# First keys over 256 tokens at a time, and the stores of rotated high parts on ScalarE's queue

## What was changed

The keys of batch 0 are computed over 256 tokens, in the second and fourth slot, instead of 128 in each; the transposes of tile 1 and tile 3 come at the end of the slot before theirs. The transposes of batch 1 start six slots later. The two stores of each rotated high part are issued by ScalarE one slot after it made that part. Further in the plan: distances between turns, sums of the context and the base product are set anew, the last normalisation chains of batch 1 are divided between VectorE and GpSimd, and in the last norm the low part is made before the token sum, with the bank handed on after the sum.

```diff
@@ -43,6 +43,7 @@
...
 LATE_TURN_US = 5.0
+LATE_SUM_US = 3.0
 TOKENS_LAG = 1
...
@@ -51,7 +52,7 @@
...
 TERMS = 3
-CHAINS_ON_VECTOR = ((1, 0), (2, 1), (3, 1))
+CHAINS_ON_VECTOR = [(which, b, t) for which, b in ((1, 0), (2, 1)) for t in range(NT)] + [(3, 1, 1), (3, 1, 3)]
 EARLY_LAGS = 2.0, 3.5, 4.5, 6.0, 9.5
...
@@ -81,11 +82,13 @@
...
         v = self.add("v", 0, 0, self.TILES, KD, VW, 2)
-        ks = [self.add("k", 0, c, self.TILES, KD, P, 4) for c in range(2)]
+        ks = [self.add("k", 0, c, [0, 1], KD, P, 4) for c in range(2)]
+        self.token_ends = [0]
         for t in range(NT):
-            for g in [v] + ks:
-                self.add_tile(g, t)
-        self.token_steps = len(self.steps) // NT
+            self.add_tile(v, t)
+            for g in ks if t % 2 else []:
+                self.add_tile(g, t // 2)
+            self.token_ends.append(len(self.steps))
         for g in range(NKV):
...
@@ -206,11 +209,11 @@
...
         for t in range(NT):
-            self.note_steps(t, range(self.token_steps * t, self.token_steps * (t + 1)))
+            self.note_steps(t, range(*self.token_ends[t:t + 2]))
             self.at.append(now)
             self.due(t, now, False)
-            now += 7.0
-        s, credit = self.token_steps * NT, 0.0
+            now += 9.0 if t % 2 else 4.0
+        s, credit = self.token_ends[NT], 0.0
         self.first_norms()
...
@@ -323,12 +326,12 @@
...
             for half in range(2):
-                at = NT + 2 + 8 * t + 4 * half
+                at = NT + 8 + 8 * t + 4 * half
                 self.note("turn", at, (1, 1, t, half))
...
     def due_norms(self, j, now, unit):
-        if self.sums and self.past(j, ("centre", self.sums[0][2]), 1, now, 0.6):
+        if self.sums and self.past(j, ("centre", self.sums[0][2]), 1, now, 0.6 if unit else LATE_SUM_US):
             b, nb, p = self.sums[0]
...
@@ -398,9 +401,11 @@
...
 
+        if unit and (j - self.first_unit_slot - PV_LAG) % (NT * GROUP) == NT * GROUP - 1:
+            return False
         if other or not self.turned:
             return True
-        return self.past(j, self.turned[-1], 3 if unit else 1, now, 2.0)
+        return self.past(j, self.turned[-1], 2 if unit else 1, now, 2.6)
 
...
@@ -417,7 +422,7 @@
...
         if g.kind == "base":
-            return self.past(j, ("tokens", 3, g.b, n, k // 4), 1, now, 0.8)
+            return self.past(j, ("tokens", 3, g.b, n, k // 4), 2 if self.units_in(j) else 1, now, 1.6)
         if g.kind == "down":
...
@@ -668,9 +673,9 @@
...
 
-            order = [(1, 0), (1, 1), (2, 0), (3, 0), (2, 1), (3, 1)]
-            mine = (which, b) in CHAINS_ON_VECTOR
-            return NT * sum((o in CHAINS_ON_VECTOR) == mine for o in order[:order.index((which, b))]) + t
+            order = [(w, c, n) for w, c in ((1, 0), (1, 1), (2, 0), (3, 0), (2, 1), (3, 1)) for n in range(NT)]
+            mine = (which, b, t) in CHAINS_ON_VECTOR
+            return sum((o in CHAINS_ON_VECTOR) == mine for o in order[:order.index((which, b, t))])
 
...
@@ -754,10 +759,6 @@
...
                 low = 1 if plan.ropes[m][0] == "k" else 2
-                e.wait_ge(a_rhi, m + 1)
-                for term in range(TERMS):
-                    if term != low:
-                        engine.dma_start(rope_dram[m, term], r["high"].bitcast(F32)).then_inc(done, 16)
                 e.wait_ge(g_rlo, m + 1)
...
@@ -879,7 +880,7 @@
...
                 elif which == 3:
-                    e.wait_ge(v_xt, low_no(3, 1, t - 1, half) + 1)
+                    e.wait_ge(v_sums, sums_no(1, t - 1, half) + 1)
                 elif which == 2:
...
@@ -891,8 +892,8 @@
...
                 last.then_inc(t_xt, 1)
-                if not own and which != 2:
-                    misc_free.append((v_xt, low_no(which, b, t, half) + 1))
+                if not own and which == 3:
+                    misc_free.append((v_sums, sums_no(b, t, half) + 1))
                 elif not own and half:
...
@@ -978,8 +979,10 @@
...
 
-                if g.kind == "v" or g.kind == "k" and g.b == 0:
+                if g.kind == "v":
                     e.wait_ge(v_xt, low_no(1, g.b, n, k // 4) + 1)
+                elif g.kind == "k" and g.b == 0:
+                    e.wait_ge(v_xt, low_no(1, 0, 2 * n + 1, k // 4) + 1)
                 elif g.kind in ("q", "k"):
...
@@ -998,7 +1001,7 @@
...
                 if g.kind in ("q", "k"):
-                    cols = m if g.b == 0 and g.kind == "k" else slice(0, S)
+                    cols = slice(2 * n * P, 2 * (n + 1) * P) if g.b == 0 and g.kind == "k" else slice(0, S)
                     hi, lo = act_t[NORM_T[g.b]][:, 0, k, cols], act_t[NORM_T[g.b]][:, 1, k, cols]
...
@@ -1015,7 +1018,7 @@
...
                 if g.kind == "k" and g.b == 0:
-                    dst = score_bank[g.nb][:, n * P:(n + 1) * P]
+                    dst = score_bank[g.nb][:, 2 * n * P:2 * (n + 1) * P]
                 else:
...
@@ -1041,12 +1044,15 @@
...
                 for s in range(first, end):
-                    if j < NT - 1 and s == first + plan.token_steps // 2:
+                    if j == 1 and s == first + 2 * KD:
                         for half in range(2):
...
                     step(s)
+                if j in (0, 2):
+                    for half in range(2):
+                        turn_tokens(1, 0, j + 1, half)
                 if 0 <= u - PV_LAG < UNITS and (u - PV_LAG) % GROUP == GROUP - 1:
...
@@ -1078,7 +1084,7 @@
...
                 src, dst = residual[b][:, t, :], xnorm[:, t % 2, :]
-                e.wait_ge(v_norm if (which, b) in CHAINS_ON_VECTOR else g_norm, norm_no(which, b, t) + 1)
+                e.wait_ge(v_norm if (which, b, t) in CHAINS_ON_VECTOR else g_norm, norm_no(which, b, t) + 1)
                 if which == 1:
...
@@ -1100,6 +1106,13 @@
...
                 engine.activation(r["high"], r["raw"], ACT.Copy).then_inc(a_rhi, 1)
+
+            def put_high(m):
+                r, low = rope_space(m), 1 if plan.ropes[m][0] == "k" else 2
+                e.wait_ge(a_rhi, m + 1)
+                for term in range(TERMS):
+                    if term != low:
+                        engine.dma_start(rope_dram[m, term], r["high"].bitcast(F32)).then_inc(d_roped[m % ROPE_SLOTS], 16)
 
...
@@ -1191,6 +1204,8 @@
...
                     take_out_inverse(gi)
+                for m in rope_high_at.get(j - 1, ()):
+                    put_high(m)
                 for m in rope_high_at.get(j, ()):
...
@@ -1307,7 +1322,7 @@
...
                     wait_ln()
-                    if (which, b) not in CHAINS_ON_VECTOR:
+                    if (which, b, t) not in CHAINS_ON_VECTOR:
                         engine.bn_aggr(mean_var[:, t, :], stats[:, t, :, :]).then_inc(v_stats, 1)
...
@@ -1323,11 +1338,11 @@
...
                 e.wait_ge(a_xt, turned_no(which, b, t, half) + 1)
+                engine.tensor_tensor(lo, src, hi.bitcast(F32), ALU.subtract).then_inc(v_xt, 1)
                 if which == 3:
...
                     engine.tensor_reduce(tok_sum[:, t, 4 * half:4 * half + 4], src, AX_X, ALU.add).then_inc(v_sums, 1)
-                engine.tensor_tensor(lo, src, hi.bitcast(F32), ALU.subtract).then_inc(v_xt, 1)
 
...
@@ -1563,7 +1578,7 @@
...
             def norm_chain(which, b, t):
-                if (which, b) in CHAINS_ON_VECTOR:
+                if (which, b, t) in CHAINS_ON_VECTOR:
                     return
```

## The computation

```python
x = x + attn(layernorm(x), w_qkv, b_qkv, w_o, b_o)       # 32 heads of 32, 8 key/value heads, rotary, causal
x = x + matmul(fake_quant(layernorm(x)), fake_quant(ctx))  # ctx (2, 1024, 1024), 8 bits
x = x + ffn(layernorm(x), W_org, lora_down, lora_up, lora_keys, Wq)
# ffn: x @ W_org.T + sum over 8 experts of softmax(mean(x) @ Wq.T @ keys.T / sqrt(128)) * (x @ down @ up)
```

## The kernel as it stood

| what | value |
|---|---|
| median of three runs | 755.93 us |
| profiled execution, its own time / its span | 755.29 us / 753.5 us |
| PE busy | 682.1 us (91%) |
| DVE, ACT, POOL busy | 437.3, 423.4, 291.9 us |
| chain that ended last: PE / DVE / ACT / POOL / DMA | 64 / 13 / 8 / 6 / 4% |
| PE waits, longest groups: first normalised tokens; low weights of POOL; q_stack from rope_dram | 9.5, 8.5, 4.9 us |

### One profiled run, no edit

How to read it: one execution, slowest core, us unless ns; L and a number is a source line. 1 busy time by engine, 2 the same in 40 slices (tenths; PEclk the granted TensorE clock), 3 DMA queues, 4 the chain that set the end, 5 groups by cost and what they waited for, 6 DMA issues and landing times.

```text
span 753.5 us, 12965 instructions
## 1 busy us (share of the span) xinstructions
PE 682.1 (91%) x4608; PEld 546.9 (73%) x4608; DVE 437.3 (58%) x1167; ACT 423.4 (56%) x1025; POOL 291.9 (39%) x340
## 2 busy tenths in 40 slices
PE   4999699999999899998888687998999696799998
PEld 4997577798777678786656575676787474688886
DVE  5685478776877536566868655243336779831112
ACT  4235387878787757698785755563314772412320
POOL 2066754534443444464304601418414022425520
PEclk9999799999999999999999799999999897999999
DMA  7605755562445724325452220406225361423102
GB/s 241 226 30 184 238 175 170 169 192 84 137 124 179 220 53 127 109 72 165 150 149 60 97 68 2 139 1 223 67 80 191 112 202 49 141 70 112 43 15 98
DMA packets 43824, 93.49 MB, mean 124 GB/s; under 512 B 5488, under 2 KB 5872, under 8 KB 42224
## 3 DMA queue, kind: packets, MB, share of 16 engines
q1 hardware_dynamic: 40176, 76.94, 30.8%
q0 software_dynamic: 3584, 15.73, 8.5%
HBM read 72.72 MB, written 19.92 MB: 123 GB/s over the span
## 4 chain that ended last, share of the span: by engine, by line
PE 64%; DVE 13%; ACT 8%; POOL 6%; issue 5%; DMA 4%; DVEq 0%; ACTq 0%
PE dense L1026 40%; PE probt L920 7%; PE score L908 5%; PE pv L935 5%; PE score L1026 3%; POOL w_lo L1575 3%; DVE stats L1307 2%; ACT prob_all L1110 2%; PE probt L892 1%; ACT stage L1066 1%; ACT w_hi L1070 1%; DMA stage<-in_w_o 1%; DVE prob_all L1356 1%; PE misc L944 1%; DVE ln_s L831 1%
## 5 line engine op out<-in xcount | busy, mean ns | idle before, releaser
L1026 PE MATMUL dense<-w_hi,act_t 128*128 128x512 f32 (+1 forms) x684 | 229.0, 397 | 18.5 <-POOL w_lo L1575 5.9
L1263 DVE CUSTOM_DVE_ANT_0 prob_all<-score,mask_sb 128x128 f32<-128x128 f32 (+3 forms) x256 | 123.2, 487 | 130.0 <-PE score L908 128.1
L1575 POOL TENSOR_TENSOR w_lo<-stage,w_hi 128x512 fp32r<-128x512 f32 x85 | 111.5, 1319 | 216.3 <-ACT w_hi L1070 216.2
L1110 ACT ACTIVATE prob_all<-prob_all,neg_max 128x128 f32<-128x128 f32 (+3 forms) x256 | 142.8, 558 | 44.6 <-DVE neg_max L1263 43.4
L1026 PEld LDWEIGHTS dense<-w_hi,act_t 128*128 128x128 f32 x684 | 130.6, 196 | 44.6 <-issue 8.0
L1026 PE MATMUL dense<-act_t,w_hi 128*128 128x512 f32 x408 | 140.3, 426 | 4.3 <-POOL w_lo L1575 2.6
L1026 PE MATMUL dense<-w_lo,act_t 128*128 128x512 f32 (+1 forms) x372 | 136.6, 388 | 1.6 <-ACT w_lo L1075 1.4
L920 PE MATMUL probt<-ident_sb,prob_all 128*128 128x128 f32 x640 | 113.8, 277 | 4.6 <-ACT prob_all L1119 4.0
L908 PE MATMUL score<-k_stack,q_stack 96*128 96x128 f32 (+3 forms) x256 | 90.7, 359 | 7.5 <-DMA q_stack<-rope_dram 4.9
L1119 ACT ACTIVATE prob_all<-probt 128x128 f32<-128x128 f32 (+3 forms) x160 | 68.7, 429 | 50.9 <-PE probt L920 50.3
L1070 ACT ACTIVATE w_hi<-stage 128x512 fp32r<-128x512 f32 x117 | 71.3, 622 | 44.1 <-PE dense L1026 30.7
(11 more groups left out here) (156 smaller groups left out, 895.6 us busy)
## 6 DMA issues: line engine op xcount, KB each, us to landing
q_stack<-rope_dram POOLq DMA_DIRECT2D x16, 768.0 KB, 7.6
stage<-in_w_qk SPq DMA_DIRECT2D x40, 256.0 KB, 2.9
rope_dram<-act_t SPq DMA_DIRECT2D x40, 256.0 KB, 3.2
stage<-in_w_o SPq DMA_DIRECT2D x32, 256.0 KB, 2.9
stage<-in_ctx_kv SPq DMA_DIRECT2D x24, 256.0 KB, 3.0
stage<-in_w_org SPq DMA_DIRECT2D x24, 256.0 KB, 2.8
xres<-in_x SPq DMA_DIRECT2D x8, 512.0 KB, 6.4
prob_all<-in_x SPq DMA_DIRECT2D x8, 512.0 KB, 6.1
```

The costliest lines, as they stand in the source:

```text
L1026: last = engine.matmul(dst, lhs, rhs, start=(k == 0 and c == 0), stop=(k == g.kts - 1 and c == len(pairs) - 1))
L1110: engine.activation(prob[:, u % P_SLOTS, 0:length], prob[:, u % P_SLOTS, 0:length], ACT.Exp, bias=neg_max[:, m:m + 1], scale=-1.0, accum_o ...
L1263: engine.tensor_tensor_reduce(prob[:, u % P_SLOTS, 0:length], score_bank[u % 2][:, 0:length], mask_sb[:, S - length:S], -1.0, HIGHEST, ALU ...
L1575: engine.tensor_tensor(slot_lo(p, 0, NW), raw_of(p), slot_hi(p, 0, NW).bitcast(F32), ALU.subtract).then_inc(g_piece, 1)
```

## Timing with the edit

The edit saved 3.0% of the run time.

| | before | after |
|---|---|---|
| device time, median | 754.84 us (753.02 to 756.32) | 732.38 us (731.82 to 733.15) |
| ratio | | 0.9704, 95% interval 0.9676 to 0.9732 |
| span of the profiled execution | 753.5 us | 731.1 us |

The forecast was 749.4 us with a range of 744 to 755. The way was right, but the gain is 22 us and not 6.5.

What follows compares the result with a forecast made beforehand. It took TensorE to bound the first four slots and later attention, with VectorE busy 33.4 of 40 us from 600 to 640 us. Sum: 755.9 - 4.0 - 1.0 - 1.5 = 749.4 us, range 744 to 755 us.

Steps and rivals of the forecast that it cites:

- danger of some 6 us: Plan's wider distances, above all at the base product: might open later gaps of some 6 us, giving 758 us.
- later attention is bound by TensorE and passes the gain on: Attention after the start: TensorE sets the pace there, so time gained earlier is kept; no size of its own.
- First keys, minus 4 us: First four slots: 9.3 us of TensorE work removed, part idled away; first keys end near 46.2 instead of 50.3 us.
- prices of the matmuls: First keys: four tiles cost 21.0 us, as 96 matmuls of 256 columns 11.7 us; 24 such matmuls take 2.93 us.
- the waits for the second and fourth tile: First four slots: TensorE idles some 3.0 us for the second tile's tokens and 2.3 us for the fourth's.
- rotation and attention would follow: After the first keys: rotation and attention start sooner too, following the 4 us gained.
- the way to the other side: Strongest counter-case: first stacks and weights arrive no sooner, DMA nearly full, and wider distances open gaps; 758 us.
- High parts stored sooner, minus 1 us: From 75 to 90 us: issuing high parts earlier and moving batch 1's transposes may give another 1 us.
- Chains on GpSimd, minus 1.5 us: From 600 to 640 us, VectorE busy 33.4 of 40 us: two chains of about 2.4 us moved give about 1.5 us.

## Afterwards

### Why the prediction was wrong

**The main cause was priced at nothing.** The 22 us do not come from the first keys or from the stores. A kernel with all of the change but those two took 731.5 us, ratio 0.970 (0.966 to 0.974), the same as the whole change. The largest part comes from two distances in the plan: the halves of batch 0's last norm are transposed two slots apart instead of three (and not in the slot where the inverse sums are transposed), and the base product (x @ W_org.T) starts two slots after its tokens instead of one. With these two alone the kernel took 739.0 us, ratio 0.979 (0.975 to 0.983), 15.8 of the 22 us. The forecast named the wider distance at the base product only as a danger of some 6 us. The step that failed is "later attention is bound by TensorE and passes the gain on". That is so from 110 to 190 us, where TensorE was busy 79.7 of 80 us. In the stretch from the first transpose of batch 0's last norm to batch 1's quantised norm (409.6 to 585.3 us) TensorE was idle 20.5 of 175.7 us, and the granted clock was 0.88 in its first third. With the two distances, the same number of matmuls and transposes took 8.8 us less idle and 6.7 us less busy time.

What TensorE waited for there was mainly of two kinds. For 9.7 us it stood at base steps, or at transposes that needed the bank, whose low part VectorE had not yet made, up to 3.3 us at a time; this fell to 5.0 us. (Of this 3.3 us are counted by their place: the profile names no releaser, but VectorE's low part ends 0.1 us before the step starts.) For 6.8 us it stood for low parts of weights that GpSimd makes; this fell to 2.3 us.

The Trainium skill (TensorE: Matmul & The Clock Gate, "Step-by-step: what each phase is for") says that TensorE lets only weight loads overtake and keeps the matmuls in program order. By that rule a step that is not ready stops the ready score behind it. This trace agrees: TensorE stood still from 458.8 to 460.5 us before a base step, and the score behind its burst started at 465.34 us, though the maximum that frees its bank had been read by 459.0 us.

**The distances need each other.** Closer turns alone gave 5.2 us and the base distance alone 2.8 us; both gave 15.8. The busy time saved in the stretch adds up (3.8 and 3.5 us alone, 6.7 together). The idle time does not (2.9 and 1.0 us alone, 8.8 together): each alone shortens the waits for VectorE's low parts, but the waits for GpSimd's low parts of weights stay at 6.7 and 7.3 us and fall to 2.3 us only with both. That is the surplus in this stretch; why GpSimd is in time only then stays open. The later context sums, the third distance, gave nothing alone (ratio 0.999) and nothing on top of the two.

**First keys, minus 4 us: measured nothing.** The prices of the matmuls were right (2.88 us for 24 of 256 columns, forecast 2.93), and so were the waits for the second and fourth tile: 3.1 and 1.9 us (3.0 and 1.9 with the keys alone), forecast 3.0 and 2.3. (The fourth tile was normalised by 36.9 us and not by 35.6, as it hangs on the third tile's low part, but TensorE was late by then too.) The term that the sum lacked is the clock. Before, the matmuls ran at full rate from about 17.5 us to the end of the first keys; with the waits between them, 24 matmuls took 4.72 instead of 2.93 us, and the stage held 31.8 us of work instead of 28.8. So 9.3 us of matmuls less came to 0.9 us, or to 1.5 us with the keys alone. The other step that failed is that rotation and attention would follow: with the keys alone the first score started 0.7 us later, as TensorE then waited 6.2 instead of 4.9 us for the first rotated queries; that the first stacks would arrive no sooner stood in the forecast as the way to the other side, and it is what happened. That kernel took 755.5 us, ratio 1.0008 (0.9985 to 1.0030).

The Trainium skill (the same page, "What's actually happening") describes a clock gate that passes half of the pulses when the engine has not been busy lately. The trace agrees: values matmuls of 256 columns followed each other every 0.12 us at full clock and every 0.21 us behind the wait for the second tile, where the granted clock was 0.50.

**High parts stored sooner, minus 1 us: not shown.** The high parts land 2.5 instead of 3.2 us after issue. The first score starts at 88.3 us before, at 89.0 with the keys alone, at 87.6 with the whole change and at 86.4 with all but keys and stores. The stores were not run alone, and 1 us is less than these runs can tell apart in the whole.

**Chains on GpSimd, minus 1.5 us: right mechanism, too small.** With this part alone the kernel took 748.6 us, ratio 0.991 (0.987 to 0.994), 6.9 us. VectorE was busy 5.4 us less in the two stretches around the last norm of batch 1, and these became 6.8 us shorter, with the clock rising from 0.90 to 1.00 in the second. The forecast took 1.5 us of the 4.8 us that two chains cost, without a reason from the rows; from 618 to 643 us VectorE was busy 22.7 of 24.6 us.

**Low part before the token sum: not priced at all.** Alone it gave 4.3 us, ratio 0.994 (0.992 to 0.997). It takes 0.69 us of VectorE's time out of each chain of transpose, high part, low part, base step, and so treats the same wait as the distances. That may be why parts overlap: distances, chains and order alone add up to 27.1 us, together they gave 22.7. The intervals of these runs are wide enough that the overlap itself is not certain.

### What to carry to other kernels

On an engine that runs its program in order, ask of each instruction whether what it needs is ready when its turn comes, and what ready work stands behind it; two distances changed by one slot each gave 15.8 us here, and 9 us less work gave nothing. Read the idle time and the clock of each stage, not the share of the span: a stage at 88% busy held 15 us here. Where two small changes give more than their sum, split the waits by what they wait for. And when work is taken out of an engine that never rests, see first whether its suppliers keep up, since gaps can cost twice, as idle time and as clock.

### What the runs showed of the hardware

- Gaps cost clock as well as time. Between 409.6 and 585.3 us both distances took 8.8 us off the idle time and 6.7 us off the busy time of the same number of matmuls and transposes, at mean granted clocks of 0.92, 1.00 and 1.00 instead of 0.88, 0.97 and 0.98. There is no fixed rate between the two: the base distance alone saved 1.0 us of idle and 3.5 us of busy time.
- Behind a gap of 1.77 us, which followed one of 1.41 us some 6 us earlier, the granted clock was 0.51 for 3.5 us.
- Keys matmuls of 128 columns followed each other every 0.110 us (48 in 5.26 us), those of 256 columns every 0.120 us (24 in 2.88 us), both at full clock: twice the columns for a tenth more time.
- The costliest link of the chain (L831, a tensor_scalar on 128 x 1) takes 0.34 us on GpSimd and 0.27 us on VectorE, and a whole chain of ten 3.9 to 4.3 and 2.3 us; the slower engine was the better place for two of the four chains.
